# First three QKV units as plain fp32 matmuls, weights packed in long rows, another order of splitting, and filler matmuls at the start

**Trace summary.** One profiled execution on the slowest core, in us unless ns is written; L12 is line 12 of the kernel. 1 busy time (PEld: TensorE's weight loads), 2 busy tenths in 40 slices (PEclk: granted clock), 3 DMA queues, 4 the chain that ended last, 5 costly groups with the idle time before them and its releaser, 6 DMA issues.

```text
span 1709.8 us, 35576 instructions
## 1 busy us (share of the span) xinstructions
PE 1681.2 (98%) x11672; PEld 1535.4 (90%) x11672; DVE 1140.3 (67%) x2724; ACT 956.3 (56%) x2165; POOL 504.2 (29%) x740
## 2 busy tenths in 40 slices
PE   6999999999999999999999999999999999999998
PEld 3799999999999999989998888888888999999998
DVE  5788888888888888888733433432346766676676
ACT  5777777777777777777854444444434333333332
POOL 1355555555555555555002111111000000000000
PEclk9999999999999999999999999999999999999999
DMA  9501111111111111112646676666356666666665
GB/s 275 146 29 55 36 47 55 55 55 39 44 55 55 55 37 46 63 57 79 218 164 230 231 241 236 240 232 229 136 190 213 207 218 208 204 215 212 203 214 180
DMA packets 111443, 244.04 MB, mean 143 GB/s; under 512 B 12160, under 2 KB 27276, under 8 KB 111376
## 3 DMA queue, kind: packets, MB, share of 16 engines
q1 hardware_dynamic: 111376, 243.17, 44.0%
HBM read 157.97 MB, written 85.16 MB: 142 GB/s over the span
## 4 chain that ended last, share of the span: by engine, by line
PE 94%; ACT 1%; DMA 1%; DVE 1%; issue 1%; SPq 1%; ACTq 0%; DVEq 0%
PE acc L1598 26%; PE acc L1811 23%; PE q_ps L673 20%; PE y_ps L736 7%; PE pt_ps L703 3%; PE ts_ps L693 3%; PE ts_ps L685 2%; PE tk_ps L685 2%; PE o_ps L709 2%; PE y_ps L653 1%; DMA ada<-ada_b_dram 1%; PE y_ps L610 1%; PE o_ps L711 1%; PE y_ps L723 1%; PE acc L1749 1%
## 5 line engine op out<-in xcount | busy, mean ns | idle before, releaser
L1334 POOL TENSOR_TENSOR rpow<-ssg,minus_half 128x8 f32<-128x8 f32 x128 | 222.4, 1738 | 316.2 <-DVE ssg L1228 316.2
L1811 PE MATMUL acc<-w_hi,a_hi 128*128 128x288 f32 x987 | 294.1, 298 | 3.1 <-DVE a_lo L1949 3.1
L1811 PE MATMUL acc<-w_lo,a_hi 128*128 128x288 f32 x987 | 291.0, 295 | 0.0
L1811 PE MATMUL acc<-w_hi,a_lo 128*128 128x288 f32 x987 | 290.7, 295 | 0.0
L1865 ACT ACTIVATE a_hi<-a_lo_raw 128x896 fp32r<-128x896 f32 x144 | 137.1, 952 | 217.2 <-PE acc L1811 216.5
L1620 ACT ACTIVATE g<-acc,fc_b 128x512 f32<-128x512 f32 (+1 forms) x162 | 102.0, 639 | 232.2 <-PE acc L1598 231.2
L921 ACT ACTIVATE pr<-ts_ps,neg_max 128x128 f32<-128x128 f32 x512 | 145.6, 368 | 96.1 <-DVE neg_max L1181 95.9
L1811 PEld LDWEIGHTS acc<-w_hi,a_hi 128*128 128x128 f32 x987 | 186.1, 189 | 6.6 <-issue 3.5
L1811 PEld LDWEIGHTS acc<-w_lo,a_hi 128*128 128x128 f32 x987 | 186.5, 189 | 0.0
L1811 PEld LDWEIGHTS acc<-w_hi,a_lo 128*128 128x128 f32 x987 | 186.4, 189 | 0.0
L1630 DVE TENSOR_TENSOR g<-g 128x256 f32<-128x256 f32 (+1 forms) x81 | 32.0, 395 | 222.5 <-ACT g L1620 222.5
(11 more groups left out here) (206 smaller groups left out, 3840.6 us busy)
## 6 DMA issues: line engine op xcount, KB each, us to landing
a_lo_raw<-gelu_sums SPq DMA_DIRECT2D x144, 384.0 KB, 3.3
gelu_sums<-g SPq DMA_DIRECT2D x63, 768.0 KB, 4.0
xin<-x_dram SPq DMA_DIRECT2D x32, 288.0 KB, 2.9
xres<-x_dram SPq DMA_DIRECT2D x32, 288.0 KB, 3.2
gate<-gate_msa_rows SPq DMA_DIRECT2D x32, 288.0 KB, 4.0
x_after_attention<-x SPq DMA_DIRECT2D x32, 288.0 KB, 2.1
row<-x_after_attention SPq DMA_DIRECT2D x32, 288.0 KB, 4.3
bias<-gated_fc_bias_rows SPq DMA_DIRECT2D x32, 288.0 KB, 4.6
```

The costliest lines, as they stand in the source:

```text
L1334: nc.gpsimd.tensor_tensor(rpow[:, :], ssg[:, :], minus_half[:, :], ALU.pow).then_inc(qk_pow, 1)
L1811: ins = nc.tensor.matmul(acc[:, bank, 0:NH], a[:, s, :], w[:, s, :], start=(k == 0 and j == 0), stop=(k == MP - 1 and j == 2))
```

**Old kernel.**

- time, median of 3: 1717.23 us (1711.56 to 1717.98)
- time of the profiled execution: 1711.62 us, span 1709.8 us
- TensorE busy: 1681.2 us (98%)
- chain that ended last: PE 94%, ACT 1%, DMA 1%, DVE 1%, issue 1%
- VectorE, ScalarE busy: 67%, 56%
- 0 to 80 us, TensorE busy in each 10 us: 3.02, 8.80, 4.41, 9.19, 9.60, 10.00, 10.00, 8.68
- 20 to 30 us, granted TensorE clock: 0.67 (1.00 in 0 to 20 us, 0.99 in 30 to 40 us)
- 0 to 80 us, VectorE busy in each 10 us: 3.31, 4.94, 5.82, 5.62, 6.50, 7.05, 6.59, 9.14
- 10 to 50 us, DMA: 254, 322, 308, 304 GB/s in each 10 us

**Computes.**

```python
mod = silu(c) @ ada_w.T + ada_b                     # six parts of 576
h = modulate(rmsnorm(x, g1, D), scale_msa, shift_msa)
qkv = h @ qkv_w.T + qkv_b                           # 16 heads of 36
q, k = rmsnorm(q, qg, HEAD_DIM), rmsnorm(k, kg, HEAD_DIM)
attn = softmax(q * HEAD_DIM ** (-0.5) @ k.T)
x = x + tanh(gate_msa) * ((attn @ v) @ proj_w.T + proj_b)
h2 = modulate(rmsnorm(x, g2, D), scale_mlp, shift_mlp)
x = x + tanh(gate_mlp) * (gelu(h2 @ fc1_w.T + fc1_b) @ fc2_w.T + fc2_b)
```

**Patch.**

- The QKV products of units 0, 1 and 2 (element 0) are made with plain fp32 operands: five matmuls of 432 columns that read the loaded weights and `h` unsplit. Unit 3 of element 0 and all later units keep the 14 passes.
- The splitting of the weights is taken from ahead of unit 0 and put into the slots: groups in the order 0, 1, 3, 2, then the two halves of the projection, one per unit. Bias rows are split with their group.
- 14 matmuls of 128x512 on zeros are put at the head of TensorE's program, and four behind the first transposes of x.
- The weights are packed on the host so that each partition reads one long run (QKV 6912 bytes, `ada_w` 4608 bytes), and the small loads are merged (gains one load, the last rows of `ada_w` and its bias one load). The order of the loads changes: `ada_w` halves 4 and 5 ahead of QKV group 1, halves 6 and 7 ahead of group 2.

```diff
+IDLE = (14, 4)
+WHOLE = 3
+SPLIT_ORDER = (0, 1, 3, 2, 4, 5)
...
-            load_ada(0, 1)
+            load_ada(0, 1, 2)
             sp.dma_start(xin[:, :], x[0]).then_inc(x_in, 16)
-            load_ada(2)
...
             load_ada(3)
             load_w(0)
+            sp.dma_start(fc2_b_rows, fc2_b.partition_broadcast(B)).then_inc(fc2_b_in, 16)
+            load_ada(4, 5)
             sp.wait_ge(x_scaled, 1)
             sp.dma_start(xin[:, :], x[1]).then_inc(x_in, 16)
             load_w(1)
-            load_ada(4, 5)
+            load_ada(6, 7)
             load_w(2)
             load_w(3)
-            load_ada(6, 7)
             load_w(4)
             load_ada(8, 9)
...
+            def keep_busy(count):
+                for _ in range(count):
+                    nc.tensor.matmul(o_ps[:, :], qs[:, 0:T], qs[:, :], start=True, stop=True)
+
+            pe.wait_ge(idle_ready, 1)
+            keep_busy(IDLE[0])
             pe.wait_ge(silu_made, 1)
...
             x_transposed(0)
+            keep_busy(IDLE[1])
             pe.wait_ge(ident_r_made, 1)
             pe.wait_ge(constants, 1)
-            pe.wait_ge(bias_split, 1)
...
+            def qkv_whole(g):
+                cols = slice(g * GC, (g + 1) * GC)
+                pe.wait_ge(w_in[g], 64)
+                for k in range(KF):
+                    nc.tensor.matmul(q_ps[:, g % 2, 0:GC], h[:, k * P:(k + 1) * P], wq_raw[:, g, k, :],
+                                     start=(k == 0), stop=False)
+                nc.tensor.matmul(q_ps[:, g % 2, 0:GC], o[0:TAIL + 1, 0:T], wq_y_raw[0:TAIL + 1, cols],
+                                 start=False, stop=True).then_inc(qkv_done, 1)
...
-                    if early == 0:
-                        pe.wait_ge(w_split, g + 1)
                     slot(b, g, early, parity)
 
             pe.wait_ge(coef_made, 2)
+            pe.wait_ge(h_made, KT)
+            pe.wait_ge(whole_tail, 1)
+            pe.wait_ge(bias_in[0], 32)
...
             square_x(0)
-            bias_hi(0)
-            w_hi(0)
             act.wait_ge(x_t, 1)
...
             h_hi_of(0, 0)
-            w_hi(1)
...
-                if early == 0 and g != 2:
-                    w_hi((2, 3, None, 4)[g])
-                if early == 1 and g == 0:
-                    w_hi(5)
-                    bias_hi(1)
+                if early == 0:
+                    w_hi(SPLIT_ORDER[g])
+                if early == 1 and g < 2:
+                    w_hi(SPLIT_ORDER[G + g])
...
             modulate(0)
-            w_lo(0)
+            nc.vector.tensor_scalar(o[0:TAIL, 0:T], x_block(KF)[0:TAIL, :], coef[0:TAIL, 1, KF, 0:1],
+                                    coef[0:TAIL, 0, KF, 0:1], ALU.mult, ALU.add).then_inc(whole_tail, 1)
             h_lo_of(0, 0)
-            w_lo(1)
...
                 if early == 0:
                     if g == 0:
-                        w_lo(2)
+                        w_lo(0)
                     if g == 1:
+                        w_lo(1)
+                    if g == 2:
                         w_lo(3)
-                    if g == 2:
...
                     if g == 3:
                         ada_row(2, 4, y_ps)
-                        w_lo(4)
+                        w_lo(2)
                 if early == 1:
                     if g == 0:
                         ada_row(3, 5, y_ps)
+                        w_lo(4)
+                    if g == 1:
                         w_lo(5)
-                        bias_lo(1)
```

More of the change, by code:

```diff
@@ L59, with build @@
 EPS2 = 1e-24
-def build(nc, x, cond_t, g1, g2, qkv_wt, qkv_b, qg, kg, proj_wt, proj_b,
+IDLE = (14, 4)
+WHOLE = 3
+SPLIT_ORDER = (0, 1, 3, 2, 4, 5)
+def build(nc, x, cond_w, cond_tail, gain_rows, qkv_w, qkv_tail, qkv_b, proj_w, proj_tail, proj_b,
           fc1_w, fc1_tail, fc1_bt, fc2_w, fc2_b, ada_wt, ada_b, out):
@@ L95, in mlp @@
                              ident, minus_half, h2_hi, h2_lo, early_pairs, places, done, x_rows, x_normed, x_scratch)
-        attention_stage(nc, x, cond_t, g1, g2, qkv_wt, qkv_b, qg, kg, proj_wt, proj_b, fc2_b, ada_wt, ada_b,
+        attention_stage(nc, x, cond_w, cond_tail, gain_rows, qkv_w, qkv_tail, qkv_b, proj_w, proj_tail, proj_b, fc2_b, ada_wt, ada_b,
                         fc1_w, fc1_tail, gate1_d, gate2_d, gb2_d, x1_d, coef, ident, minus_half,
@@ L234, in w1_tails_lo, with attention_stage @@
                             ).then_inc(done, 1)
-def attention_stage(nc, x, cond_t, g1, g2, qkv_wt, qkv_b, qg, kg, proj_wt, proj_b, fc2_b, ada_wt, ada_b,
+def attention_stage(nc, x, cond_w, cond_tail, gain_rows, qkv_w, qkv_tail, qkv_b, proj_w, proj_tail, proj_b, fc2_b, ada_wt, ada_b,
                     fc1_w, fc1_tail, gate1_d, gate2_d, gb2_d, x1_d, coef, ident, minus_half,
@@ L249, in sem @@
             return ctx.enter_context(nc.semaphore(name))
-        wq_hi = sb("wq_hi", [P, KF, 3 * D], F32R)
-        wq_raw, wq_lo = landing(nc, sb, "wq_lo", [P, KF, 3 * D])
+        wq_hi = sb("wq_hi", [P, G, KF, GC], F32R)
+        wq_raw, wq_lo = landing(nc, sb, "wq_lo", [P, G, KF, GC])
         wq_x_raw, wq_x = landing(nc, sb, "wq_x", [P, 3 * D])
         wq_y_raw, wq_y = landing(nc, sb, "wq_y", [P, 3 * D])
-        wp_hi = sb("wp_hi", [P, KF, D], F32R)
-        wp_raw, wp_lo = landing(nc, sb, "wp_lo", [P, KF, D])
+        wp_hi = sb("wp_hi", [P, 2, KF, NH], F32R)
+        wp_raw, wp_lo = landing(nc, sb, "wp_lo", [P, 2, KF, NH])
         wp_x_raw, wp_x = landing(nc, sb, "wp_x", [P, D])
@@ L337, in attention_stage, with nth, aside_x, aside_b @@
         x_r = nc.alloc_sbuf_tensor_at("second_r", [P, 2], F32, offset=places.small() + 128)
+        def nth(n):
+            return SPLIT_ORDER.index(n) + 1
+        def aside_x(n):
+            at = nth(n) % 2 * GC
+            return aside[:, at:at + steps[n][2]]
+        def aside_b(n):
+            at = (2 + nth(n) % 2) * GC
+            return aside[:, at:at + steps[n][2]]
         def aside_of(n):
@@ L391, in attention_stage @@
         w_split = sem("w_split")
-        bias_hi_done = sem("bias_hi_done")
-        bias_split = sem("bias_split")
+        w_main_hi = sem("w_main_hi")
+        w_main_split = sem("w_main_split")
         x_squared = sem("x_squared")
@@ L440, in attention_stage @@
         second_made = sem("second_made")
+        idle_ready = sem("idle_ready")
+        whole_tail = sem("whole_tail")
         memory.close()
@@ L443, in attention_stage @@
                                     gated_done, o_normed, tile_split), x_rows, x_normed, x_scratch)
-        steps = [(qkv_wt, g * GC, GC, (wq_raw, wq_x_raw, wq_y_raw), (wq_hi, wq_lo, wq_x, wq_y)) for g in range(G)]
-        steps += [(proj_wt, c * NH, NH, (wp_raw, wp_x_raw, wp_y_raw), (wp_hi, wp_lo, wp_x, wp_y)) for c in range(2)]
+        steps = [((qkv_w[g], qkv_tail[g]), g * GC, GC, (wq_raw[:, g, :, :], wq_x_raw, wq_y_raw),
+                  (wq_hi[:, g, :, :], wq_lo[:, g, :, :], wq_x, wq_y)) for g in range(G)]
+        steps += [((proj_w[c], proj_tail[c]), c * NH, NH, (wp_raw[:, c, :, :], wp_x_raw, wp_y_raw),
+                   (wp_hi[:, c, :, :], wp_lo[:, c, :, :], wp_x, wp_y)) for c in range(2)]
         biases = ((qkv_b, 3 * D, wq_y_raw, wq_y), (proj_b, D, wp_y_raw, wp_y))
@@ L490, in load_w @@
             def load_w(n):
-                src, c0, cols, (raw, x_raw, y_raw), _ = steps[n]
+                (main, tail), c0, cols, (raw, x_raw, y_raw), _ = steps[n]
                 c = slice(c0, c0 + cols)
-                sp.dma_start(raw[:, :, c], src[0:KF * P, c].rearrange("(k p) n -> p k n", p=P)
-                             ).then_inc(w_in[n], 16)
+                sp.dma_start(raw.rearrange("p k n -> p (k n)"), main).then_inc(w_in[n], 16)
                 for dst in (x_raw[0:TAIL, c], x_raw[TAIL:P, c], y_raw[0:TAIL, c]):
-                    sp.dma_start(dst, src[KF * P:D, c]).then_inc(w_in[n], 16)
+                    sp.dma_start(dst, tail).then_inc(w_in[n], 16)
             def load_ada(*halves):
@@ L503, in load_ada @@
                         sp.wait_ge(ada_done, j - ADA_BUFS + 1)
-                    c0 = PARTS[i] * D + (j % 2) * NH
-                    cols, landed = slice(c0, c0 + NH), ada_in[j % ADA_BUFS]
+                    q, landed = 2 * PARTS[i] + j % 2, ada_in[j % ADA_BUFS]
                     dst = ada[:, j % ADA_BUFS, :, :]
[L507 to L514, removed]
-            load_ada(0, 1)
+                    sp.dma_start(dst[:, 0:KF, :].rearrange("p k n -> p (k n)"), ada_wt[q]).then_inc(landed, 16)
+                    sp.dma_start(dst[0:TAIL + 1, KF, :], ada_b[q]).then_inc(landed, 16)
+            sp.dma_start(condt[:, 0:KF, :].rearrange("p k b -> p (k b)"), cond_w).then_inc(cond_in, 16)
+            sp.dma_start(condt[0:TAIL, KF, :], cond_tail).then_inc(cond_in, 16)
+            load_ada(0, 1, 2)
             sp.dma_start(xin[:, :], x[0]).then_inc(x_in, 16)
-            load_ada(2)
-            for i, g in enumerate((g1, g2, qg, kg)):
```

(101 more changed lines are left out.)

1 line of the change is left out of this document (removed).

**Estimate beforehand.** TensorE was taken to bound the kernel after the first 80 us. Of 8 us removed, added costs take 5 to 6, leaving about 3 us below the profiled 1711.6 and the median of 1717.2: likeliest 1712 us, range 1703 to 1719.

**Outcome.** Run time stayed within half a per cent, up by 0.24%.

| | before | after |
|---|---|---|
| median of nine executions | 1713.34 us (1711.56 to 1718.28) | 1718.85 us (1717.45 to 1719.72) |
| ratio after to before | | 1.0024 (95% interval 1.0015 to 1.0034) |
| profiled execution, span | 1711.62, 1709.8 us | 1719.67, 1717.8 us |
| TensorE busy | 1681.2 us (98%) | 1695.1 us (99%) |

The change costs a quarter of a per cent. TensorE is busy for 13.9 us more while it does almost the same work: the filler counts as busy (the two groups of filler matmuls span 5.36 and 2.06 us), and so does a matmul at half clock.

The account below looks back on a forecast made before the run.

Parts of the forecast that it names:

- Its other side: Slots 1 to 5: splits push ScalarE and VectorE behind TensorE for several units; waits of 10 us, time about 1722 us.
- what is removed, 8 us: Start to unit 0: about 4 us of split wait, 1.2 of `ada_w` load wait, 1.3 by filler, 1.5 in unit 0.
- the 1.5 us set down for the clock of unit 0: Unit 0, run at a clock of 0.67 from 26.75 to 31.3 us before, saves another 1.5 us.
- the 2.8 us set down for it and for the clock of unit 0: Filler saves 1.3 us on the first 20 `ada_w` matmuls; unit 0, at a clock of 0.67 before, saves 1.5 us.
- the plain products, 2.4 us: Units 0 to 2: five plain fp32 matmuls take about 3.8 us against 3.0, adding 2.4 us for three units.
- 2 to 3 us of new waits in the slots of units 2 and 3: Slot 2: exponentials lose their cover and group 3's split (1.64 us ScalarE, 2.09 VectorE) is in series, adding 2 to 3 us.
- the winning side for unit 0: Among the savings: 1.5 us in unit 0, which ran at a clock of 0.67 before.
- 1 us in the second element: Second element: perhaps 1 us of new waits, VectorE being already 91% busy in 70 to 80 us.
- from 80 us on nothing changes: The change acts only on the first 80 of 1710 us; after that TensorE bounds the kernel, its work untouched.

**Why the prediction was wrong.**

It forecast 1712 us, faster by some 3 us, or 0.25 to 0.3%. The time is 0.24% longer. Its gains came about; its price for what follows them was far too low, and one loss it did not see. That 1718.85 us still lies below the 1719 at which its range ended is due to the width of the range, not to its sum. Its other side (1722 us, splits in the slots that push ScalarE behind, waits of 10 us) had what came in kind, but the sum did not use it.

**The main cause of the slower time** is where the weights are split now. With the split taken from ahead of unit 0 and put into the slots of units 2 and 3 and of the second element, ScalarE has five more copies (3.8 us, from 46.88 to 50.65 us) between the exponentials and the copies `qs` and `ks` that the next scores need. The chain from the scores of unit 2 to those of unit 3 grew by just that, from 5.13 to 8.83 us. TensorE waits, and behind the waits it ran at half clock (granted clock 0.50 in 50 to 56 us). The change was 5.9 us ahead at the slot of unit 2, and 4.9 us behind 47 us later. With the splits, the split products of units 0 to 2 and the order of the loads put back, and the long rows, the merged loads and the filler kept, the chain took 5.12 us and the kernel 1713.45 us against 1718.85, a ratio to before of 0.9994 against 1.0024. Some 1.7 us of this gain are a drift in the later loop, told below, that went with it.

**Right: what is removed, 8 us.** The wait of 5.3 us for the first split went, the first `ada_w` matmuls came to 5.04 instead of 6.36 us, and the waits for loads went. Unit 0 started 5.6 us earlier. The lead at slot 2 was 5.9 us after two plain units that cost 0.8 us more each than split ones, so about 7.5 us had been removed. Of the 1.5 us set down for the clock of unit 0 only half came: it took 4.53 us (21.11 to 25.64) at a granted clock of 0.87 in 20 to 30 us, where unit 1 took 3.82. Without the filler the `ada_w` matmuls behind unit 0 came 4.3 us later (29.93 against 25.64 us): in that one execution the filler was worth more than the 2.8 us set down for it and for the clock of unit 0.

**Right: the plain products, 2.4 us.** Unit 1 took 3.82 us (30.62 to 34.44) against 2.98 of passes in the kernel before: 0.8 us each, three times.

**Wrong: 2 to 3 us of new waits in the slots of units 2 and 3.** From the start of slot 2 to the `ada_w` matmuls behind unit 3 it took 9.37 us before (45.35 to 54.72) and 17.13 after (39.42 to 56.55). Less 0.8 for the plain product, that is 7.0 us. The mechanism was the one forecast: exponentials no longer under a product, and a split in series. The 7.0 us are three parts. The whole product ahead of the scores of unit 2 cost 1.2 us beside its own 0.8 (3.99 us from the start of the slot to the scores, 1.97 before). The five copies on ScalarE cost 3.7 us (8.83 from scores to scores, 5.13 before). From the scores to the `ada_w` matmuls it took 2.0 us more (4.31 against 2.27), at half clock.

The last two are what the forecast sized wrong. First, it counted the large copy of the split (1.64 us) and VectorE's part, not the four small copies beside it nor what stands behind all five on ScalarE. When group 3 was split a slot earlier and group 1 in its stead, unit 3 found its weights ready and its scores still waited 3.33 us for `ks`, again 8.84 us behind the scores of unit 2; readiness alone was worth 0.6 us. Secondly, the waits of 1.24, 0.87 and 0.19 us were followed by half clock, which the sum left out though it had counted just that on the winning side for unit 0. With filler in these waits, the scores began at the same 52.2 us, but the granted clock in 50 to 60 us was 1.00 instead of 0.66 and the next `ada_w` matmuls came 1.96 us earlier. That kernel took 1715.91 us, a ratio to before of 1.0009; in the profiles, 1.96 us of its gain are from here.

The Trainium skill, in TensorE: Matmul & The Clock Gate, HAM oscillation, says that waits between bursts of matmuls can put the engine back to its half clock, so that the next burst starts slow. Its case has single waits for DMA that are longer than any of these three. The trace agrees on what follows: in 50 to 60 us the granted clock is 0.66, and four passes took 1.64 us after the waits, 0.95 with filler. The same page, under its architectural detail, calls the queue of ScalarE strictly first in, first out; the trace agrees in that `qs`, whose transposes had ended at 47.46 us, started only at 51.13 us, behind the last split copy and one copy of the softmax.

**Wrong: 1 us in the second element.** From the `ada_w` matmuls behind unit 3 to the transposes of element 2 it took 26.60 us before and 29.68 after, and another 1.0 us was lost by element 3: 4.1 us. The half of the projection that is split in slot 1 of that element holds up `ks` by 1.7 us, again with a low clock behind (0.83); the last 0.6 us of that clock fall on the transposes of element 2 (1.31 us against 0.74). Split in slot 0, under 5 us of `ada_w` matmuls, it cost less: the kernel took 1716.58 us, a ratio to before of 1.0008 against 1.0024, and lost 2.8 us less between elements 1 and 3.

**Wrong: from 80 us on nothing changes.** The loop has the same instructions, and still the kernel fell back by another 2.1 us from element 3 to 28, about 0.15 us in each pass of two elements. The first row maximum of a pass started 0.26 us after its scores instead of 0.14, and the projection waits behind it. Eleven tiny memsets on VectorE ahead of the loop removed the drift altogether (5.85 us behind at element 3, 5.96 at element 28), though the ratio of the times hardly moved (1.0021 against 1.0024, in intervals of 0.001 to either side). So the delay hangs on what stands in VectorE's instruction stream ahead of the loop. That it is the place of the loop in that stream is the likeliest reading and not shown.

The Trainium skill, in Advanced Engine Details and Errata, ISA Cache, says that an engine keeps its instructions in only two cache lines of 256 instructions each. A loop start that falls badly between them could be such a delay; no run here shows the cache itself, so that is a reading and not a finding. With the splits put back VectorE has as many instructions as in the changed kernel (2731) and the kernel drifts by only 0.35 us, so their mere count does not decide it.

**The sum.** Less 5.9 us, plus 7.8 in the slots of units 2 and 3, 3.1 and 1.0 in the second element, 2.1 in the loop, comes to 8.1 us, the difference of the two profiled executions (8.0). The forecast's own terms did not quite give its 3 us either: 2.4, 2 to 3 and 1 are 5.4 to 6.4, which leaves 1.6 to 2.6 of the 8. The medians differ by 5.5 us and the ratio stands for 4.1, since the executions of the kernel before spread up to 1718.28 us. The forecast also took its baseline from three of these, with a median of 1717.2; of nine it was 1713.3.

Open: why the clock stayed up in 80 to 90 us when only the waits of unit 3 had been filled, although the wait of 1.7 us at 79 to 81 us was unchanged. That gain of 1.1 us is not explained by what was changed; without any filler the clock stayed up there too, behind a wait of 1.71 us. So a wait of this length is followed by half clock in some executions and not in others. Whether the split copies on another engine would save the time was not tried.

**What to carry to other kernels.**

Work that is moved out of one long wait into a pipeline's slots has to be priced by what stands behind it on its in-order engine, not by when its own result is needed: put it into slots where the bottleneck engine is covered for longer than the work takes, and look for the next copy that releases it. Count the clock on both sides: here waits of about a microsecond each cost TensorE 2 us more at half clock, and filler matmuls in them did not delay the scores behind. Before a change at the start is blamed or praised by a few microseconds, set the same instruction of each loop pass of both kernels side by side; a drift through an untouched loop is a matter of its own.

**What the runs showed of the hardware.**

- An untouched loop can run slower by what stands ahead of it: VectorE's first row maximum of a pass came 0.26 us after its scores, and 0.14 us after them with 11 more instructions ahead of the loop. Twelve passes showed it, and the drift of 2.1 us went with it.
- Waits of 1.24 and 0.87 us with 1 us of matmuls between were followed by half clock; the same waits with 5 and 4 filler matmuls in them were not (granted clock 0.66 against 1.00). A single wait of 1.7 us was followed by a low clock in the changed kernel (0.83 in 80 to 90 us) and by none (1.00) with that filler, and by none without any filler.
- Without filler at the start the first 20 plain fp32 matmuls of 288 columns took 7.74 us, with it 5.04; in the kernel before, also without it, 6.36. Why the two kernels without filler differ is not known; each has one profiled execution.
